# Another order of the same steps on five engine queues of a four-layer graph kernel

## The edit

All five tables get new numbers. No step is added or taken away, no instruction, tile or wait is changed, and the fixed head of the loads stays; the rotation of the eight PSUM banks follows TensorE's new order. Steps of the first pairs and of the weights, from the diff (eight numbers: pairs 0 to 7):

```diff
 PE_PLAN = {
-    "ax": (4.07, 8.31868, 15.896, 27.7661, 34.7, 45.7159, 53.5373, 68.3494),
-    "k": (5.59146, 12.26, 12.84, 23.34, 76.5594, 101.07, 114.546, 115.226),
-    "h1": (7.72035, 14.2607, 24.07, 32.8561, 42.4, 52.11, 60.4791, 76.0327),
-    "s2": (13.5436, 21.9663, 28.5191, 37.78, 51.1718, 59.58, 74.9369, 82.33),
-    "as2": (17.94, 26.74, 31.6035, 45.9538, 57.1375, 65.3644, 79.03, 98.3899),
-    "setup_w2_mean": 21.0569,
-    "s3": (25.0991, 30.49, 36.45, 57.4732, 64.3785, 77.3944, 91.16, 112.556),
+    "ax": (3.93, 8.55, 12.47, 24.42, 37.88, 42.47, 46.58, 68.09),
+    "h1": (7.15, 11.07, 16.54, 27.99, 43.77, 47.44, 56.90, 81.12),
+    "s2": (13.34, 18.58, 22.31, 36.47, 49.28, 55.50, 71.23, 106.49),
+    "as2": (15.67, 21.45, 26.69, 40.74, 54.63, 63.82, 76.31, 109.19),
+    "k": (17.94, 27.55, 31.82, 48.85, 74.47, 88.74, 99.18, 120.39),
+    "s3": (19.98, 25.28, 32.26, 45.17, 60.58, 73.07, 90.05, 132.24),
+    "gcn": (23.72, 30.26, 40.04, 52.09, 64.68, 77.18, 98.48, 140.36),
+    "setup_w2_mean": 29.39,
...
-    "attend0": (101.889, 118.692, 133.35, 147.96, 159.49, 170.973, 173.41, 182.49),
+    "attend0": (82.53, 101.67, 112.11, 128.61, 141.06, 160.81, 176.34, 189.71),
...
-    "hop2": (136.252, 153.724, 169.961, 177.14, 188.98, 202.1, 207.764, 207.881),
+    "hop2": (147.39, 163.35, 177.83, 186.79, 194.87, 203.76, 209.93, 214.68),
 }
 ACT_PLAN = {
-    "setup_w1": 0,
-    "adjT_hi": (5.28, 6.69, 30.4954, 38.5166, 42.437, 62.8356, 75.25, 87.3043),
-    "setup_w2": 5.87845,
-    "ax_hi": (6.1, 13.4919, 21.2613, 29.3561, 37.14, 46.1556, 55.9222, 70.7547),
-    "h1": (9.19, 18.14, 25.6713, 36.7363, 43.777, 54.6956, 65.1132, 78.4934),
-    "setup_hyp_w1T": 13.6394,
-    "setup_w_qkv": 16.0164,
-    "s2": (16.26, 23.06, 30.0813, 39.31, 51.5008, 62.2256, 73.8592, 88.473),
-    "setup_hops": 19.53,
...
+    "setup_w1": 4.90,
+    "ax_hi": (5.44, 9.62, 13.54, 25.49, 39.30, 45.38, 52.68, 69.16),
+    "setup_w2": 5.93,
+    "adjT_hi": (6.47, 7.36, 34.50, 35.16, 54.65, 64.16, 65.59, 86.63),
+    "h1": (10.12, 15.44, 18.89, 32.52, 45.88, 50.71, 62.68, 85.15),
+    "s2": (14.95, 20.72, 24.90, 38.80, 52.18, 58.25, 72.84, 108.09),
+    "setup_hyp_w1T": 23.99,
+    "setup_hops": 35.77,
+    "setup_w_qkv": 53.93,
...
 DVE_PLAN = {
-    "setup_w2g": 10.43,
-    "h1_lo": (12.74, 17.2709, 27.32, 36.91, None, None, None, None),
+    "h1_lo": (12.08, 17.61, 21.24, 35.01, None, None, None, None),
+    "setup_w2g": 14.78,
...
```

More of the change, by code:

```diff
@@ L33 @@
 PE_PLAN = {
[6 rows of a table removed]
-    "setup_wa": 23.4279,
-    "s3": (25.0991, 30.49, 36.45, 57.4732, 64.3785, 77.3944, 91.16, 112.556),
-    "gcn": (29.82, 34.03, 41.73, 61.8156, 73.6994, 81.67, 97.6275, 117.75),
[13 rows of a table removed]
-    "score": (106.667, 124.05, 138.192, 152.35, 164.302, 175.747, 179.881, 187.344),
-    "prob": (109.549, 126.92, 141.362, 156.04, 168.51, 180.82, 184.69, 192.404),
[5 rows of a table removed]
-    "s_row": (128.33, 145.57, 159.27, 169.91, 182.656, 195.65, 199.85, 202.474),
-    "hop1": (132.04, 150.38, 164.159, 174.62, 185.849, 198.942, 203.19, 205.867),
@@ L65 @@
-    "hop2": (136.252, 153.724, 169.961, 177.14, 188.98, 202.1, 207.764, 207.881),
[6 rows of a table added]
+    "gcn": (23.72, 30.26, 40.04, 52.09, 64.68, 77.18, 98.48, 140.36),
[4 rows of a table added]
+    "setup_wa": 38.74,
[10 rows of a table added]
+    "score": (96.42, 110.05, 121.26, 144.72, 154.69, 170.61, 186.36, 194.53),
+    "prob": (101.46, 113.16, 127.96, 151.93, 164.22, 178.69, 189.06, 197.79),
[5 rows of a table added]
+    "s_row": (129.66, 140.14, 158.32, 169.96, 186.57, 196.17, 201.70, 208.31),
+    "hop1": (142.11, 159.94, 173.64, 180.40, 191.82, 200.83, 207.44, 212.20),
+    "hop2": (147.39, 163.35, 177.83, 186.79, 194.87, 203.76, 209.93, 214.68),
@@ L66 @@
 }
 ACT_PLAN = {
-    "setup_w1": 0,
-    "adjT_hi": (5.28, 6.69, 30.4954, 38.5166, 42.437, 62.8356, 75.25, 87.3043),
-    "setup_w2": 5.87845,
-    "ax_hi": (6.1, 13.4919, 21.2613, 29.3561, 37.14, 46.1556, 55.9222, 70.7547),
-    "k": (7.16, 12.1533, 14.1813, 24.48, 79.2306, 103.04, 114.58, 115.29),
-    "setup_w3": 7.81,
-    "h1": (9.19, 18.14, 25.6713, 36.7363, 43.777, 54.6956, 65.1132, 78.4934),
-    "setup_hyp_w1T": 13.6394,
-    "setup_w_qkv": 16.0164,
-    "s2": (16.26, 23.06, 30.0813, 39.31, 51.5008, 62.2256, 73.8592, 88.473),
@@ L78 @@
-    "setup_hops": 19.53,
[L79 to L84, removed]
[8 rows of a table removed]
-    "exp": (108.993, 124.271, 139.209, 153.64, 165.97, 177.2, 183.3, 189.82),
[6 rows of a table removed]
-    "edge": (128.75, 145.99, 159.69, 170.87, 183.614, 196.32, 200.26, 203.38),
@@ L101 @@
-    "norm3": (143.277, 164.441, 175.649, 181.78, 193.945, 207.508, 212.82, 215.03),
+    "setup_w1": 4.90,
+    "ax_hi": (5.44, 9.62, 13.54, 25.49, 39.30, 45.38, 52.68, 69.16),
+    "setup_w2": 5.93,
+    "adjT_hi": (6.47, 7.36, 34.50, 35.16, 54.65, 64.16, 65.59, 86.63),
[8 rows of a table added]
+    "kx_hi": (32.03, 43.29, 60.78, 71.43, 92.52, 108.59, 117.34, 150.73),
+    "setup_hops": 35.77,
[5 rows of a table added]
+    "setup_w_qkv": 53.93,
+    "norm1": (75.48, 94.86, 101.02, 118.79, 135.75, 154.04, 168.63, 183.37),
+    "setup_w_s": 76.55,
[3 rows of a table added]
@@ L102 @@
+    "exp": (98.00, 111.05, 122.00, 147.08, 157.80, 172.93, 187.12, 195.72),
[6 rows of a table added]
+    "edge": (131.42, 141.37, 159.36, 174.34, 188.66, 196.87, 203.02, 208.73),
+    "norm3": (165.97, 185.06, 198.51, 204.66, 206.23, 216.36, 217.46, 219.32),
 }
 DVE_PLAN = {
-    "weight": (4, 7.97566, 9.25782, 17.0141, 21.9099, 27.953, 80.6288, 111.288),
-    "incidence": (0.365917, 7.72516, 9.09, 15.4741, 21.2017, 26.2433, 78.4411, 105.881),
-    "edge_sum": (2.61791, 8.04566, 9.51, 17.0841, 21.5917, 27.257, 80.86, 106.651),
@@ L107 @@
[L107 to L114, removed]
@@ L115 @@
-    "setup_w3": 8.49,
-    "setup_w2g": 10.43,
-    "h1_lo": (12.74, 17.2709, 27.32, 36.91, None, None, None, None),
[L118 to L125, removed]
[4 rows of a table removed]
-    "kx_lo": (37.51, 49.4593, 65.9521, 84.12, 89.5555, 106.64, 117.15, 132.998),
[4 rows of a table removed]
@@ L135 @@
-    "moments_lnh": (44.4, 61.0764, 81.6514, 90.52, 96.7775, 119.7, 141.32, 152.21),
-    "variance_lnh": (45.27, 61.3464, 82.2814, 91.93, 100.099, 121.93, 141.6, 153.945),
[9 rows of a table removed]
-    "scored": (106.266, 123.502, 137.954, 151.81, 164.108, 175.31, 180.32, 186.625),
-    "max": (108.178, 124.712, 139.29, 153.36, 165.592, 176.87, 182.97, 188.037),
-    "prob_inv": (109.178, 125.952, 140.16, 154.18, 166.308, 177.7, 183.8, 190.347),
-    "prob_row": (109.728, 126.152, 140.38, 154.86, 167.5, 179.25, 184, 190.568),
@@ L150 @@
-    "prob": (111.298, 127.472, 141.81, 156.52, 168.84, 181.12, 184.98, 192.437),
[5 rows of a table removed]
-    "s_col": (128.2, 144.88, 159.478, 169.82, 183.17, 195.05, 199.47, 202.72),
-    "e_max": (130.4, 147.15, 161.517, 173.658, 185.2, 197.48, 201.81, 204.57),
-    "sums": (133.927, 150.696, 165.559, 175.58, 187.42, 200.55, 204.063, 207.026),
-    "sums_inv": (134.197, 152.526, 165.819, 175.87, 187.79, 200.81, 204.9, 207.656),
[10 rows of a table removed]
+    "setup_w1": 5.58,
+    "ax_lo": (6.33, 10.26, 14.18, 26.67, 39.93, 46.02, 53.60, 72.72),
@@ new lines @@
+    "incidence": (6.93, 11.68, 22.00, 29.48, 47.37, 55.14, 75.17, 89.38),
+    "setup_w2": 7.34,
+    "edge_sum": (10.85, 12.84, 23.09, 36.50, 50.05, 81.78, 82.19, 91.32),
+    "edge_floor": (11.31, 13.93, 23.54, 36.96, 68.48, 82.52, 83.98, 98.72),
+    "edge_inv": (11.52, 24.97, 26.43, 41.10, 71.76, 85.48, 91.81, 106.14),
+    "weight": (11.60, 23.01, 29.88, 36.42, 38.22, 78.80, 81.10, 91.24),
+    "h1_lo": (12.08, 17.61, 21.24, 35.01, None, None, None, None),
+    "setup_w3": 13.17,
+    "setup_w2g": 14.78,
@@ new lines @@
+    "h2_lo": (18.54, 24.13, 29.96, 43.43, None, None, None, None),
+    "setup_w2_beta": 19.29,
+    "s3_lo": (22.41, 28.88, 38.30, 48.70, 62.94, 75.57, 94.07, 138.86),
+    "deg_floor": (24.89, 38.14, 46.69, 55.06, 78.72, 100.42, 101.77, 124.54),
[5 rows of a table added]
+    "deg_rec": (31.76, 46.61, 48.54, 56.30, 85.56, 106.22, 113.66, 155.57),
+    "kx_lo": (32.66, 47.78, 63.54, 74.57, 93.48, 109.23, 119.73, 151.45),
+    "setup_w2c": 33.26,
+    "degree": (34.93, 48.62, 52.29, 72.04, 91.16, 110.64, 116.75, 157.03),
@@ new lines @@
+    "h_pre0": (37.48, 56.38, 69.60, 80.44, 98.80, 116.09, 130.10, 159.83),
+    "h_pre1": (38.90, 64.14, 76.17, 89.79, 101.96, 118.34, 138.20, 162.86),
+    "setup_w_s": 40.53,
+    "stats_h0": (44.34, 61.95, 72.12, 83.39, 101.17, 121.88, 136.49, 164.38),
+    "stats_h1": (46.77, 68.56, 79.56, 92.28, 107.45, 125.61, 140.61, 168.91),
+    "moments_lnh": (49.29, 76.83, 80.16, 95.22, 110.48, 129.21, 148.87, 169.66),
+    "hT_lo0": (49.45, 70.29, 78.12, 92.88, 105.38, 126.96, 135.89, 166.85),
+    "setup_w2c_lo": 50.85,
@@ new lines @@
+    "hT_lo1": (55.71, 73.97, 87.11, 97.88, 116.83, 133.20, 148.19, 173.27),
```

(40 more changed lines are left out.)

## The computation

```python
x = _layernorm(x + _L0_gnn_ref(x, adj, W1, b1, W2, b2, W3, b3))     # three graph convolutions
x = _layernorm(x + _L1_gnn_ref(x, adj, W1, b1, gamma, beta, W2, b2)) # two hypergraph convolutions, width 512
x = _layernorm(x + _L2_gnn_ref(x, adj, W_qk, W_v))                   # masked attention scores, softmax over nodes
x = _layernorm(x + _L3_gnn_ref(x, adj, Wv, bv, aw, ab, Wk, bk))      # diffusion over three hops
...
def _gcn_layer(x, adj, W, b):
    support = jnp.einsum('bnf,fh->bnh', x, W)
    return jnp.einsum('bnm,bmh->bnh', adj, support) + b
```

## The kernel as it stood

| what | before |
|---|---|
| median time of 3 runs | 254.05 us (253.44 to 254.52) |
| span of the profiled execution, slowest core | 254.1 us |
| spans of the eight cores | 249.2 to 254.1 us |
| TensorE busy | 226.6 us (89%) |
| weight loads of TensorE busy | 203.7 us (80%) |
| VectorE busy | 191.4 us (75%) |
| ScalarE busy | 144.5 us (57%) |
| GpSimd busy | 111.8 us (44%) |
| TensorE's share of the chain that ended last | 66% |
| share of that chain in the load of w_qkv | 7% |

### Its profile

The page is one execution under the profiler, slowest core; times in us unless marked ns, Lnnn a source line. Parts: engine busy times, 40 slices in busy tenths (PEclk is TensorE's granted clock), DMA queues, the critical chain, the costliest instruction groups (busy, mean ns, idle before and its releaser), DMA issues.

```text
span 254.1 us, 4883 instructions; the slowest of 8 cores (249.2 to 254.1 us)
## 1 busy us (share of the span) xinstructions
PE 226.6 (89%) x1460; PEld 203.7 (80%) x1460; DVE 191.4 (75%) x627; ACT 144.5 (57%) x315; POOL 111.8 (44%) x153
## 2 busy tenths in 40 slices
PE   6556499989999999999999999999999999799960
PEld 5456488989899999999989977888797888578740
DVE  1685669795856658869979949987986988865883
ACT  2521386676756657762837745547537674557632
POOL 2470066367744763461437226144472253414343
PEclk9999859999999999999999999999999999989995
DMA  4999940002000000000000000001001010001003
GB/s 122 258 151 154 275 139 0 1 3 63 0 3 1 3 0 3 1 0 4 0 0 3 0 1 3 0 4 41 3 3 41 0 43 29 15 0 44 3 5 119
DMA packets 8713, 9.75 MB, mean 38 GB/s; under 512 B 880, under 2 KB 7280, under 8 KB 8688
## 3 DMA queue, kind: packets, MB, share of 16 engines
q1 hardware_dynamic: 8688, 9.45, 15.0%
HBM read 7.35 MB, written 2.10 MB: 37 GB/s over the span
## 4 chain that ended last, share of the span: by engine, by line
PE 66%; DVE 12%; DMA 7%; issue 5%; SPq 4%; ACT 4%; DVEq 0%; POOLq 0%; ACTq 0%; POOL 0%
PE bank L531 16%; PE bank L532 14%; PE bank L533 14%; DMA w_qkv_raw<-in_w_qkv 7%; PE bank L546 5%; PE bank L735 3%; PE bank L539 3%; PE bank L668 3%; SPq L487 2%; PE bank L653 2%; PE bank L729 2%; DVE ln_stats L970 2%; DVE x L1139 1%; PE bank L686 1%; PE bank L692 1%
## 5 line engine op out<-in xcount | busy, mean ns | idle before, releaser
L1298 POOL TENSOR_TENSOR ln_rstd<-ln_var_eps,neg_half 128x2 f32<-128x2 f32 x32 | 22.9, 716 | 53.8 <-DVE ln_var_eps L980 53.3
L784 ACT ACTIVATE x<-x,ln_shift,ln_rstd 128x256 f32<-128x256 f32 x48 | 26.2, 597 | 8.4 <-POOL ln_shift L1302 8.3
L531 PE MATMUL bank<-w2c_hi,hT_hi 128*128 128x256 f32 x64 | 18.6, 291 | 0.0
L970 DVE BATCH_NORM_STATS2 ln_stats<-x 128x6 f32<-128x256 f32 x48 | 17.8, 412 | 0.1
L532 PE MATMUL bank<-w2c_lo,hT_hi 128*128 128x256 f32 x64 | 17.9, 279 | 0.0
L533 PE MATMUL bank<-w2c_hi,hT_lo 128*128 128x256 f32 x64 | 17.8, 279 | 0.0
L838 ACT ACTIVATE h_act<-h_act 128x512 f32<-128x512 f32 x16 | 10.1, 631 | 13.3 <-DVE h_act L1072 13.1
L760 ACT ACTIVATE y<-bank 128x512 f32<-128x512 f32 x16 | 9.6, 597 | 12.9 <-PE bank L533 12.9
L1072 DVE SCALAR_TENSOR_TENSOR h_act<-bank,deg_inv,hyp_b_row 128x512 f32<-128x512 f32 x16 | 11.8, 746 | 5.9 <-PE bank L533 3.4
L1324 POOL TENSOR_TENSOR y<-y,bk_sum 128x512 f32<-128x512 f32 x8 | 10.3, 1282 | 10.3 <-ACT y L760 10.3
L531 PE MATMUL bank<-w_hop_hi,x3T_hi 128*128 128x512 f32 x32 | 14.7, 459 | 0.0
(11 more groups left out here) (182 smaller groups left out, 846.6 us busy)
## 6 DMA issues: line engine op xcount, KB each, us to landing
x_in<-in_x SPq DMA_DIRECT2D x8, 256.0 KB, 7.1
out<-y SPq DMA_DIRECT2D x8, 256.0 KB, 2.2
adjT<-in_adjT SPq DMA_DIRECT2D x8, 128.0 KB, 5.1
x<-in_w SPq DMA_DIRECT2D x3, 256.0 KB, 5.6
qkv<-in_w_hop SPq DMA_DIRECT2D x2, 384.0 KB, 13.5
y<-in_hyp_w2T SPq DMA_DIRECT2D x1, 512.0 KB, 11.2
h_act<-in_hyp_w1T SPq DMA_DIRECT2D x1, 512.0 KB, 11.6
w_qkv_raw<-in_w_qkv SPq DMA_DIRECT2D x1, 384.0 KB, 18.5
```

Of the source, the lines that this page charges most:

```text
L531: mm(dst, lhsT[0], rhs[0], start=start, stop=False)
L784: nc.scalar.activation(buf[p][:, g, :], buf[p][:, g, :], ACT.Identity, bias=shift[n][p][:, g:g + 1], scale=rstd[n][p][:, g:g + 1]).then_in ...
L970: v.bn_stats(stats[n][p][:, g, :], src).then_inc(stated[n].sem, 1)
L1298: gp.tensor_tensor(rstd[n][p][:], var_eps[n][p][:], neg_half[:], ALU.pow).then_inc(rooted[n].sem, 1)
```

## A guess before measuring

The prediction took TensorE to bound the kernel. It expected 10 to 11 of some 18 us back in the first 50 us and nothing later: 254 - 10.5 gives 243.5 us, 8 times in 10 between 236 and 252.

## Measured

Faster: a run takes 4.4% less time than it did.

The kernel with the new order takes 243.02 us (median of 4 runs, 242.69 to 243.31), against 253.81 us for the kernel before on the same chip: a ratio of 0.956, 95% interval 0.954 to 0.959, or 10.8 us less. Now and then an execution of any kernel falls into a slower state with a lower clock on some cores, and the medians here leave such executions out. The profiled execution's span is 241.1 us on its slowest core (238.6 to 241.1 us over the eight).

What follows compares the result with a forecast made beforehand.

Steps and rivals of the forecast that it cites:

- The head: First 50 us of the trace: some 18 us of TensorE idle or slow time, of which 10 to 11 us come back.
- 7 us of idle: Start of the kernel: TensorE idle that stays for the first load and the split of w1, estimated at 7 us.
- 2 us of a new wait: ax of pair 3 now stands early and its load lands only at about 28.8 us; about 2 us.
- some half-speed work: First 50 us: part of TensorE's work at the lower clock stays; no size of its own given.
- The knot on ScalarE: Split of w_qkv ahead of the first copy of s holds ScalarE until 30.25 us; TensorE waits 3.62 us; new order removes it.
- The middle: Stretch between the first 50 us and the last 29: should stay full, with no gain or loss counted.
- The tail: Last 29 us, with 8.87 us of TensorE idle: the same last chain stays, so no gain is given.
- the end's fixed chain: Last steps of the kernel (hop2, residual, norm, store): the same in the new order, so nothing is gained there.
- The rival that was named: New order asks TensorE for VectorE's results too early: 2 us on each of eight pairs, 16 us, about 259 us; slower: 0.12.

## Review

### Why the prediction was right in its total and wrong in its parts

**The total.** 243.5 us was forecast, in a range of 236 to 252; 243.02 us was measured. The reason given for it was a gain of 10 to 11 us in the first 50 us and nothing elsewhere. That is not what happened.

**The head.** The forecast read some 18 us of loss in the first 50 us and expected 10 to 11 back, though its own terms for what stays (7 us of idle, 2 us of a new wait, some half-speed work) leave at most 9.3. The trace after loses 7.9 us there in place of 18.3, so 10.4 came back; the 7 us of idle that were to stay were 7.8. The further wait of about 2 us, for the load of pair 3, did not come: that step of TensorE ran at 30.5 us without a wait. Some half-speed work did stay, and it too shrank: TensorE's matmuls ran at half pace until about 18.3 us in place of 26.6, an estimated 2.5 us on top that the forecast, which counted the lower clock from 25 us on only, did not have.

**The knot on ScalarE.** The forecast named the split of w_qkv, which stood ahead of the first copy of s and waited for its load until 30.25 us. Put ahead of that copy again in the otherwise new order, it cost 8.6 us (251.65 us), and TensorE waited 10.6 us for that copy. But taking it (and the split of the hop weights) out of the way in the old order made the kernel no faster: 257.1 us against 253.9. In the old order TensorE had waits of its own there, for GpSimd at `k` (2.6 us in the kernel before, 4.8 us on the slowest core with the splits moved). A wait in the chain was a cost of that place in that order, and not a sum to be had back by moving one step.

**The middle.** "The middle should stay full" is the first step that failed. From 50 to 100 us the new order loses 5.6 us where the old lost 1.2. With the first 55 us in the old order and all the rest in the new, that stretch idles for only 0.9 us, so the loss came with the new head. GpSimd has more to do there than before (37.2 us busy in place of 29.7), since the splits of w_qkv and of the hop weights now come late. One compare on VectorE, usually 0.22 us, took 1.85 us beside such a split, and TensorE waited 1.85 us for the steps behind it. Moving that compare behind them gave 1.9 us (241.15 us). The Trainium skill, "SBUF — State Buffer", section "Who interferes with whom", says that VectorE in a 2-port mode, which `tensor_scalar` can enter, and GpSimd hold one port pair in turn, and that the later one "fully blocks". The trace agrees: the two compares took 0.86 and 1.85 us and ended within 0.1 us of the end of the GpSimd instruction that ran when they began.

**The tail.** Giving the later part nothing is the second step that failed, and it is the larger one. With the first 55 us in the old order and all the rest in the new, the kernel took 247.6 us: 6.3 of the 10.8 us, and 6.4 of 10.3 by the mean over all cores. With only the first 50 us or so in the new order and the rest in the old, it took 257.5 us, slower than before. So **the main cause of the measured gain is the new order of the later steps**; the new head adds 4.6 us to it (247.6 to 243.0), its saving less what the stretch behind it takes. On the slowest core of one execution each, the traces part the gain more evenly: 10.4 - 4.4 = 6.0 us for the head with that stretch, 5.0 us for the later half.

The forecast saw the 8.9 us idle in the last 29 and took them for the end's fixed chain. That much was right: 8.1 us of idle stay at the end of the new kernel. What went is the loss from 200 to 225 us (1.46 us of waits and a clock of 0.93), 1.0 us between 100 and 200, and 0.8 us of the end. With the new order from 207 us on alone the kernel took 254.35 us, from 175 us on 252.7, from 95 us on 249.1. So by these runs most of the gain needs steps between 95 and 175 us, where TensorE is nearly full in either kernel, and it is collected after 200 us, where 12.1 us of loss become 8.1; but in the two late mixes TensorE also waited where the old order meets the new (3.4 us idle from 200 to 225 us in the one, 2.7 us from 150 to 200 in the other), and how much of the difference is due to that is open. After 200 us the old order, which had put off the attend chains (the first at 127 us instead of 103), had three softmax chains within 14 us, and its 1.46 us of waits up to 225 us were all at steps of these chains. That the spacing of the chains is the reason fits this, and so do waits of 1.4 and 1.5 us for the softmax row in those two mixes; no run moved the chains alone, so which of the later steps matter is not shown.

**Why the sum still held.** That the total came within half a microsecond was luck: the 4.4 us lost in the middle and the 5.0 us won from 100 us on, neither of them forecast, nearly cancel. The rival that was named, lost time from an order too early for VectorE, was real in kind, about 4 us and not 16.

### What to carry to other kernels

A full engine in the middle of a trace is no proof that the order there doesn't matter: here the steps behind the first 55 us were worth 6.3 us in another order, though TensorE was full or nearly so from 100 to 200 us in both. What it is full with may decide whether anything is left to fill the waits at the end. To find where an order gains, join two orders at several times and see the gain grow with the stretch that is new; and expect the joins themselves to cost: look at the waits there before the gain is put down to a stretch. A step that waits for a late load belongs behind the steps that feed the busiest engine, but once its companions are put off together, they meet later.

### What the runs showed of the hardware

The same wait (1.85 us on core 4, 1.84 us on core 0) costs more on one core than on another. From 75 to 100 us of the new kernel, all eight cores are busy for 22.3 to 22.4 us; on cores 1, 4 and 7 the granted clock is 0.93, on the others 1.00. Core 4, the slowest, is busy for 22.35 us at 0.93; core 0 has this row:

```profile
75.00:100.00 25.00, 22.36 (x163) 20.91 (x162) 22.58 (x60) 14.28 (x30) 17.75 (x21) 1.00 0.00 1
```

After its waits core 4 ran from about 90 to 93.5 us at 1.2 GHz, half of full speed; by its mean clock that is 25 x 0.07, about 1.7 us, on top of a loss that both cores share. A place that is short of work by a microsecond or two was thus paid for differently by the cores here, and the slowest sets the time.
